# Four graph layers on one core: the first layer, graph attention over edges, moved into the fused loop of the second and third

## The chip, the cores and the metric

The kernel runs on one core of one Trainium2 chip. The metric is the device time of one execution in microseconds, as the median of several.

## The reference

x holds 64 graphs of 128 nodes with 256 features. Four layers follow each other, each of the form `x = x + layer(relu(layernorm(x)))`. All use the same adjacency matrix `adj` (128 x 128).

```
# layer 1 (GAT): edge scores, softmax over nodes, ELU
h = einsum('bnc,cf->bnf', x, W)
e = leaky_relu(s1[:, :, None] + s2[:, None, :], 0.2) * mask     # s1 = h a1, s2 = h a2
y = elu(softmax(e) @ h + beta * h)
# layer 2: attention of 8 heads, masked by adj, with q, k, v and output projections
# layer 3 (GRU), three steps: a = adj h; z, r = sigmoid(...); hv = tanh(a W5 + (r h) U5); h = (1-z) h + z hv
# layer 4: (adj x) weight + bias
```

## The kernel before

All of x stays in SBUF (`x_res`). The graphs are worked in 16 groups of 4. Every product is done in float16 parts, high and low: `product` (L53) issues three matmuls per block of the contraction, so an operand first has to be split. ScalarE writes the high part, VectorE or GpSimd the low part.

There are four stages, each a `Block` of its own with a barrier between: `load_constants` splits the weights, `gat_layer` is layer 1, `attention_and_gates` is layers 2 and 3 in one fused loop, `conv_layer` is layer 4. In `gat_layer` a five-stage software pipeline works on groups `ahead`, `norm`, `front`, `mid` and `back`, and TensorE also does the transposes, in float32 (L516, L523).

In the fused loop a body has three slots. In each slot one GRU step runs: slot 1 step 0 of group g, slots 0 and 2 steps 1 and 2 of group g-1. Between the pieces of a step stand the side places of the attention, `side(0)` to `side(8)`: even places up to 6 score one graph (`score_graph`), the odd ones and 8 are `others(now, 0)` to `others(now, 4)`, which mix, project out and project q (place 3), k (place 5) and v (place 8). Groups in attention run ahead: `norm` is g+4, `front` g+3, `now` g+2, `late` g+1, `start` g. Body d works on g = d; bodies -4 to 17 exist, of which 2 to 11 are in the loop (five passes of two bodies), the others are written out.

Each engine executes its own list in order and waits for semaphores. SyncE issues the transposes by DMA (`turn_norm`, `turn_state`, `turn_prob`, `turn_mixed`), one queue. On TensorE a body begins with `neighbours` (A times the state, into `a_ps`), `gate_from_h`, then a place, `gates_from_a` (the reset gate's product, and behind its tanh `r_ready` the update gate's), `turn` of an ended group, a place, `candidate`, a place. `side_ps` are four PSUM banks: bank 0 is also `mix_ps`, bank 1 `out_ps`, banks 2 and 3 `front_ps` for q, k and v. `normed` and `att_rows` are single buffers that all normalisations or rows of the attention go through.

In the lines of the trace: `mid_a_ps<-adjT,mid_rows` is `neighbours`; `mid_side_ps<-mid_kT,mid_qT` scores; L865 is `normalise`, L878 `a_low`, L946 the low part of q or k, L1041 `change` (candidate minus state), L1141 `rows_high`, L1163 the reset gate's tanh.

Of the kernel before, what the change touches and what calls it, by code (L numbers as in the profile page):

```python
# [17 lines left out]
F32 = mybir.dt.float32  # L18
# [6 lines left out]
P = 128  # L25
# [50 lines left out]

def load_constants(nc, sem, dram, k):

    with ExitStack() as ctx:
# [30 lines left out]
        def _(sp):  # L110
# [6 lines left out]
            sp.dma_start(k.beta[:], dram["beta"]).then_inc(small_in, 16)  # L117
            sp.dma_start(raw[:, 2:RAW_SLOTS, :], view[:, 2:RAW_SLOTS, :]).then_inc(weights_in, 16)

            sp.dma_start(k.x[:, group(0), :], dram["x"].rearrange("b n d -> n b d")[:, group(0), :]).then_inc(k.x_in, 16)  # L120

        @block.vector
        def _(dve):
# [52 lines left out]
            step(dve.tensor_tensor(k.attn_bias[:, 0, :], crow[:], rows[:, ROWS["bo"], :], ALU.add))  # L176

# [66 lines left out]
def gat_layer(nc, sem, dram, k):  # L244

    with ExitStack() as ctx:
        def sb(name, shape, dt=F32):
            return ctx.enter_context(nc.sbuf_tensor("gat_" + name, shape, dt))

        def ps(name, shape):  # L250
            return ctx.enter_context(nc.psum_tensor("gat_" + name, shape, F32))

        class s:
            settled = sem("gat_settled")
            stats = sb("stats", [P, GROUP, 6])
# [12 lines left out]
        row_sum = sb("row_sum", [P, GROUP])
        inv_sum = sb("inv_sum", [P, GROUP])
        probT = sb("probT", [P, 2, GROUP, NODES], F16)  # L270
        y = sb("y", [P, GROUP, FEATURES])
        y_neg = sb("y_neg", [P, GROUP, FEATURES])
        y_exp = sb("y_exp", [P, GROUP, FEATURES])

        hT_ps = ps("hT_ps", [P, CHUNKS, TOKENS])
        e_ps = ps("e_ps", [P, GROUP, NODES])
        wh_ps = ps("wh_ps", [P, GROUP, FEATURES])
        probT_ps = ps("probT_ps", [P, GROUP, NODES])
        att_ps = ps("att_ps", [P, GROUP, FEATURES])

        x_in = k.x_in
        moments_ready = sem("gat_moments_ready")
        rstd_step = sem("gat_rstd_step")
        shift_step = sem("gat_shift_step")
        normed_ready = sem("gat_normed_ready")
        hT_turned = sem("gat_hT_turned")
        hT_hi = sem("gat_hT_hi")
        hT_lo = sem("gat_hT_lo")
        e_ready = sem("gat_e_ready")
        e_copied = sem("gat_e_copied")  # L290
        leaky_ready = sem("gat_leaky_ready")
        masked_ready = sem("gat_masked_ready")
        max_ready = sem("gat_max_ready")
        shifted_ready = sem("gat_shifted_ready")
        prob_ready = sem("gat_prob_ready")
        sum_step = sem("gat_sum_step")
        wh_ready = sem("gat_wh_ready")
        wh_hi = sem("gat_wh_hi")
        beta_wh_ready = sem("gat_beta_wh_ready")
        wh_lo = sem("gat_wh_lo")  # L300
        probT_turned = sem("gat_probT_turned")
        probT_hi = sem("gat_probT_hi")
        probT_lo = sem("gat_probT_lo")
        att_ready = sem("gat_att_ready")
        y_ready = sem("gat_y_ready")
        y_neg_ready = sem("gat_y_neg_ready")
        y_exp_ready = sem("gat_y_exp_ready")
        y_pos_ready = sem("gat_y_pos_ready")
        x_step = sem("gat_x_step")
        block = ctx.enter_context(nc.Block())  # L310

        def pipeline(eng, body):

            def step(i, j):
                body(i, i - 1, i - 2, i - 3, i - 4, j)
            body(0, None, None, None, None, 1)
            body(1, 0, None, None, None, 0)
            body(2, 1, 0, None, None, 1)  # L320
            body(3, 2, 1, 0, None, 0)
            step(4, 1)
            step(5, 0)
            with eng.Fori(3, GROUPS // 2) as pairs:
                step(pairs * 2, 1)
                step(pairs * 2 + 1, 0)
            n = GROUPS
            body(None, n - 1, n - 2, n - 3, n - 4, 1)
            body(None, None, n - 1, n - 2, n - 3, 0)
            body(None, None, None, n - 1, n - 2, 1)  # L330
            body(None, None, None, None, n - 1, 0)

        def later(g):

            return not isinstance(g, int) or g > 0
# [1359 lines left out]
```

## Time and profile before

| what | us |
|---|---|
| median of three runs (1495.73 to 1499.22) | 1495.74 |
| the profiled execution | 1495.08 |
| its span | 1493.2 |
| TensorE / VectorE busy | 1196.5 / 1031.8 |
| ScalarE / GpSimd busy | 872.3 / 838.6 |
| share of the 16 DMA engines, dynamic queue | 34.1% |

The span is the part of the execution that the profiler records. "Busy" counts the time in which an engine works on an instruction; idle time of an engine that no other waits for costs nothing. The granted clock is the share of TensorE's 2.4 GHz that the throttle let through; 0.5 is 1.2 GHz.

### The profile page before, as it was taken

The numbers are of one execution on the slowest core, as the hardware profiler recorded it, in microseconds if no ns is written. First come the engines' busy times: TensorE is split into PE (matmuls) and PEld (weight loads), VectorE is DVE, ScalarE is ACT, GpSimd is POOL, SyncE is SP. The second block draws the span as 40 slices with busy tenths as digits, with TensorE's granted clock in tenths as the row PEclk, the third lists the DMA queues.
The fourth block names the chain that finished last, engine by engine and source line by source line (L and its number), as shares of the span: only waits on it lengthen the run. The fifth ranks groups of instructions, "written<-read, shape, count | busy, mean of one in ns | idle before, by whom it ended". The sixth has DMA issues, their size and how long they took to land. (4 is left out here: it accounts for less than half of the span.)

```text
span 1493.2 us, 30740 instructions
## 1 busy us (share of the span) xinstructions
PE 1196.5 (80%) x10406; PEld 707.0 (47%) x10406; DVE 1031.8 (69%) x2806; ACT 872.3 (58%) x1771; POOL 838.6 (56%) x779
## 2 busy tenths in 40 slices
PE   0777772555798989999898999989898999995476
PEld 0555551233454555455455545545554554542465
DVE  6788984456658686685768668576776655542897
ACT  1676772444575666657566665757566574442574
POOL 3365663144555666555566655566665566442585
PEclk9998996766999999999999999999999999998799
DMA  4420000244364434534433453443345443110022
GB/s 141 133 71 0 0 1 15 46 75 83 57 100 75 68 65 79 83 65 82 79 65 64 80 82 65 82 79 65 64 79 92 69 68 68 29 29 15 29 97 101
DMA packets 322419, 98.44 MB, mean 66 GB/s; under 512 B 301936, under 2 KB 322160, under 8 KB 322288
## 3 DMA queue, kind: packets, MB, share of 16 engines
q1 hardware_dynamic: 322288, 96.70, 34.1%
q8 instruction: 81, 1.33, 0.4%
q14 instruction: 50, 0.41, 0.1%
HBM read 12.79 MB, written 8.39 MB: 14 GB/s over the span
## 5 line engine op out<-in xcount | busy, mean ns | idle before, releaser
L61 PE MATMUL mid_gate_ps<-mid_aT,w_split 128*128 128x512 f16 x1152 | 261.9, 380 | 28.0 <-ACT mid_r L1163 27.5
L1052 POOL TENSOR_TENSOR mid_rh<-mid_r,mid_rh 128x512 f16<-128x512 f32 x96 | 109.6, 1162 | 140.9 <-ACT mid_rh L1169 140.9
L61 PEld LDWEIGHTS mid_gate_ps<-mid_aT,w_split 128*128 128x128 f16 x1152 | 107.9, 98 | 167.9 <-ACT mid_r L1163 42.5
L916 DVE CUSTOM_DVE_ANT_0 mid_score<-mid_side_ps,mask_bias 128x128 f32<-128x128 f32 x512 | 114.2, 285 | 89.6 <-PE mid_side_ps L1381 66.9
L1074 POOL TENSOR_TENSOR mid_prob<-mid_score,mid_prob 128x512 f16<-128x512 f32 x128 | 153.2, 1217 | 25.5 <-ACT mid_prob L1203 25.5
L1194 ACT ACTIVATE mid_score<-mid_score,mid_row_min 128x128 f32<-128x128 f32 x512 | 160.5, 391 | 11.2 <-DVE mid_row_min L916 11.1
L1041 POOL TENSOR_TENSOR mid_new<-mid_new,mid_h 128x512 f32<-128x512 f32 x96 | 121.7, 1280 | 46.6 <-ACT mid_new L1148 46.0
L1046 POOL TENSOR_TENSOR mid_hT<-mid_h,mid_hT 128x512 f16<-128x512 f32 x64 | 72.7, 1157 | 133.7 <-ACT mid_hT L1158 133.7
L61 PE MATMUL mid_a_ps<-mid_aT,w_split 128*128 128x512 f16 x576 | 134.1, 383 | 11.5 <-DVE x_res L905 11.5
L61 PE MATMUL mid_a_ps<-mid_rh,w_split 128*128 128x512 f16 x576 | 132.3, 379 | 4.3 <-POOL mid_rh L1052 4.3
L61 PE MATMUL mid_gate_ps<-mid_hT,w_split 128*128 128x512 f16 x576 | 133.9, 383 | 0.0
L878 DVE TENSOR_TENSOR mid_aT<-mid_a_ps,mid_aT 128x512 f16<-128x512 f32 x96 | 64.8, 689 | 88.0 <-ACT mid_aT L1153 88.0
L61 PE MATMUL mid_side_ps<-mid_att_hT,w_split 128*128 128x512 f16 x384 | 97.2, 407 | 23.4 <-DMA mid_att_hT<-mid_att_rows 19.8
L1169 ACT CAST mid_rh<-mid_r 128x512 f16<-128x512 f32 x96 | 57.3, 616 | 96.2 <-DVE mid_r L885 96.2
L1148 ACT ACTIVATE mid_new<-mid_a_ps,bias_h 128x512 f32<-128x512 f32 x96 | 64.4, 682 | 62.1 <-PE mid_a_ps L61 62.1
L1080 POOL TENSOR_TENSOR mid_mixed_split<-mid_mixed,mid_mixed_split 128x256 f16<-128x256 f32 x64 | 47.3, 739 | 91.9 <-ACT mid_mixed_split L1210 91.9
L935 DVE TENSOR_TENSOR x_res<-x_res,mid_side_ps 128x256 f32 (+1 forms) x64 | 26.7, 417 | 99.6 <-PE mid_side_ps L61 99.2
L61 PE MATMUL mid_a_ps<-adjT,mid_rows 128*128 128x128 f16 x1152 | 75.8, 223 | 21.1 <-DMA mid_rows<-mid_hT 12.6
L61 PEld LDWEIGHTS mid_a_ps<-mid_rh,w_split 128*128 128x128 f16 x576 | 55.4, 98 | 75.2 <-POOL mid_rh L1052 10.1
L61 PEld LDWEIGHTS mid_a_ps<-mid_aT,w_split 128*128 128x128 f16 x576 | 54.5, 99 | 76.2 <-DVE x_res L905 15.6
L885 DVE SCALAR_TENSOR_TENSOR mid_r<-mid_r,mid_h 128x512 f32<-128x512 f32 x96 | 75.0, 818 | 20.8 <-ACT mid_r L1163 20.8
L893 DVE SCALAR_TENSOR_TENSOR mid_new<-mid_z,mid_new 128x512 f32<-128x512 f32 x96 | 72.5, 794 | 15.6 <-POOL mid_new L1041 15.6
(145 smaller groups left out, 2679.6 us busy)
## 6 DMA issues: line engine op xcount, KB each, us to landing
x_res<-in_x SPq DMA_DIRECT2D x16, 512.0 KB, 3.8
out<-x_res SPq DMA_DIRECT2D x16, 512.0 KB, 2.9
raw_weights<-in_weights SPq DMA_DIRECT2D x1, 3328.0 KB, 15.0
mid_probT<-mid_prob SPq DMA_TRANSPOSE x64, 4.6
mid_mixedT<-mid_mixed_split SPq DMA_TRANSPOSE x64, 2.5
rows<-in_rows SPq DMA_DIRECT2D x1, 512.0 KB, 4.1
mid_rows<-mid_hT SPq DMA_TRANSPOSE x32, 5.1
raw_weights<-in_weights SPq DMA_DIRECT2D x1, 256.0 KB, 2.8
```

The costliest lines, as they stand in the source:

```text
L61: last = pe.matmul(out, stationary(a, c), moving(b, c), start=start and c == 0 and n == 0, stop=stop and c == chunks - 1 and n == len(PART ...
L878: dve.tensor_tensor(aT[:, LO, c, :], a_ps[:, c, :], aT[:, HI, c, :], ALU.subtract).then_inc(a_lo, 1)
L885: dve.scalar_tensor_tensor(r[:, c, :], r[:, c, :], 1.0, step.st.h[:, c, :], ALU.add, ALU.mult).then_inc(rh_full, 1)
L893: dve.scalar_tensor_tensor(new[:, c, :], z[:, c, :], 1.0, new[:, c, :], ALU.add, ALU.mult).then_inc(gated_ready, 1)
L916: last = dve.tensor_tensor_reduce(score[x.parity][:, 4 * h + i, :], side_ps[:, i, nodes(h)], k.mask_bias[:, 0, :], -scale, FAR, ALU.add, A ...
L1041: pool.tensor_tensor(new[:, c, :], new[:, c, :], step.st.h[:, c, :], ALU.subtract).then_inc(change_ready, 1)
L1046: pool.tensor_tensor(step.st.hT[:, LO, c, :], step.st.h[:, c, :], step.st.hT[:, HI, c, :], ALU.subtract).then_inc(h_lo, 1)
L1052: pool.tensor_tensor(rh[:, LO, c, :], r[:, c, :], rh[:, HI, c, :], ALU.subtract).then_inc(rh_lo, 1)
L1074: pool.tensor_tensor(prob[x.parity][:, LO, heads(h), :], score[x.parity][:, heads(h), :], prob[x.parity][:, HI, heads(h), :], ALU.subtract ...
L1148: act.activation(new[:, c, :], a_ps[:, c, :], ACT.Tanh, bias=k.bias_h[:, c:c + 1]).then_inc(new_ready, 1)
L1169: act.copy(rh[:, HI, c, :], r[:, c, :]).then_inc(rh_hi, 1)
L1194: last = act.activation(score[x.parity][:, i, :], score[x.parity][:, i, :], ACT.Exp, scale=-1.0, bias=row_min[:, x.parity, i:i + 1])
```

## The change

`gat_layer` is gone. Its work is part of the fused loop, now `graph_layers`, whose body has three more groups: `load` (g+7, the DMA of x), `fresh` (g+6, normalisation and the edge scores), `mid` (g+5, softmax over edges and h W) and `norm` (g+4, as before, but with the end of layer 1 ahead of it). Bodies -6 to 17 exist; 2 to 7 are in the loop (three passes), since the written-out tail begins at `GROUPS - 8`.

The normalised rows are transposed by DMA (`turn_fresh`, `turn_edges`) and no longer on TensorE. `h_full` is `normed` under another shape and `gat_rows` is `att_rows`: both are shared with the attention's norm, with waits. The edge scores use PSUM bank 0 (`edge_ps`), h W and the mixing banks 2 and 3 (`wide_ps`), which are also `front_ps`. The -1 of the ELU is put into `attn_bias` in the setup. x's first load is issued ahead of the large weights.

On TensorE a body has `transformed` (h W of `mid`) at place 1, v's projection at place 7 (the eighth) and `edges` of `fresh` and `mix_edges` of `mid` at place 8 (the ninth).

```diff
+            def edges(at):
+                pe.wait_ge(gat_hT_in, (at.index + 1) * 16)
...
+                product(pe, edge_ps, lambda a, c: k.attn_vecs[:, a, 1, c, :], lambda m, c: gat_hT[:, m, :, c, :],
+                        stop=False, loose=True)
+                for b in range(GROUP):
+                    last = product(pe, edge_ps[:, b, :], lambda a, c: gat_hT[:, a, b, c, :],
+                                   lambda m, c: k.attn_vecs[:, m, 0, c, :], start=False, loose=True)
+                last.then_inc(edge_sum, 1)
+            def transformed(at):
+                if at.from_group(1):
+                    pe.wait_ge(y_ready, at.index * GROUP)
...
+            def mix_edges(at):
+                pe.wait_ge(gat_probT_in, (at.index + 1) * 16)
+                pe.wait_ge(wh_lo, (at.index + 1) * 2)
...
@@ score_graph
+                if now.mid and i == 0:
+                    pe.wait_ge(edge_ready, now.mid.index + 1)
+                if now.norm and i == 0:
+                    pe.wait_ge(y_ready, (now.norm.index + 1) * GROUP)
+                if now.mid and i == 1:
+                    pe.wait_ge(wh_lo, (now.mid.index + 1) * 2)
@@ others
+                if now.fresh and i == 4:
+                    if now.mixing(3):
+                        pe.wait_ge(mixed_ready, now.mixing(3).n + 1)
+                    edges(now.fresh)
...
+                if now.mid and i == 0:
+                    transformed(now.mid)
+                if now.mid and i == 4:
+                    if f:
+                        pe.wait_ge(v_lo, (f.index + 1) * CHUNKS)
+                    mix_edges(now.mid)
-                if f and i == 4:
+                if f and i == 3:
                     pe.wait_ge(k_lo, (f.index + 1) * CHUNKS)
                     project_v(f)
@@ VectorE
+            def layer_out(at):
+                dve.wait_ge(gat_inv_ready, at.index + 1)
...
+                    dve.scalar_tensor_tensor(y[:, b, :], wide_ps[:, b, :], gat_inv[:, b:b + 1], y[:, b, :],
+                                             ALU.mult, ALU.add).then_inc(y_ready, 1)
...
+                dve.scalar_tensor_tensor(xg, y[:], 0.0, xg, ALU.max, ALU.add).then_inc(x_relu, 1)
...
-                if now.now:
-                    v_low(now.now)
+                if now.mid:
+                    edge_max(now.mid)
                 if step:
                     a_low(step)
+                if now.norm:
+                    layer_out(now.norm)
...
+                if now.mid:
+                    wh_low(now.mid)
+                    edge_mask(now.mid)
                 renorm(now, 0)
+                if now.fresh:
+                    fresh_stats(now.fresh)
@@ GpSimd
+                if now.norm:
+                    add_layer(now.norm)
...
+                if now.fresh:
+                    fresh_rstd(now.fresh)
...
+                if now.mid:
+                    edge_low(now.mid)
...
+                if now.fresh:
+                    fresh_low(now.fresh)
@@ ScalarE
+            def wh_high(at):
+                if at.from_group(1):
+                    act.wait_ge(mixed_in, at.index * 2)
+                    act.wait_ge(gat_done, at.index)
...
+            def layer_exp(at):
+                act.wait_ge(x_relu, at.index + 1)
+                act.activation(y[:], y[:], ACT.Relu, scale=-1.0).then_inc(y_neg, 1)
+                act.wait_ge(y_neg, at.index + 1)
+                act.activation(y[:], y[:], ACT.Exp, scale=-1.0).then_inc(y_exp, 1)
@@ pipeline
-            for d in range(-4, 2):
+            for d in range(-6, 2):
                 body(Body(0, d))
-            with eng.Fori(1, (GROUPS - 4) // 2) as pairs:
+            with eng.Fori(1, (GROUPS - 8) // 2) as pairs:
```

TensorE at the end of a body in the loop, before: the last rows of slot 2, from the z products to the loop's edge.

```order
L61 MATMUL mid_side_ps<-mid_v,mid_probT 128x33 x24
L61 MATMUL mid_side_ps<-w_split,mid_mixedT 128x256 x6
L61 MATMUL mid_a_ps<-mid_aT,w_split 128x512 x12
L61 MATMUL mid_a_ps<-mid_rh,w_split 128x512 x12
L61 MATMUL mid_side_ps<-w_split,mid_att_hT 128x256 x24
```

The same place with the change.

```order
L61 MATMUL mid_side_ps<-mid_v,mid_probT 128x33 x24
L61 MATMUL mid_side_ps<-w_split,mid_mixedT 128x256 x6
L61 MATMUL mid_side_ps<-w_split,mid_att_hT 128x256 x24
L61 MATMUL mid_a_ps<-mid_aT,w_split 128x512 x12
L61 MATMUL mid_a_ps<-mid_rh,w_split 128x512 x12
L61 MATMUL mid_side_ps<-mid_gat_hT,attn_vecs 128x512 x6
L61 MATMUL mid_side_ps<-attn_vecs,mid_gat_hT 128x128 x24
L61 MATMUL mid_side_ps<-mid_gat_wh,mid_gat_probT 128x256 x12
```

v's projection went ahead of the candidate's products, and the edge scores of one group and the mixing of another stand behind them.

ScalarE in slot 0 of a body in the loop, before: from the high part of a (L1153) to the reset state's.

```order
L1153 CAST mid_aT<-mid_a_ps 128x512 x2
L1203 CAST mid_prob<-mid_score 128x512 x2
L1141 ACTIVATE mid_rows<-mid_normed 128x512 x2
L1210 CAST mid_mixed_split<-mid_mixed 128x256
L1163 ACTIVATE mid_r<-mid_gate_ps,bias_r 128x512 x2
L1169 CAST mid_rh<-mid_r 128x512 x2
```

The same place with the change, where L1085 is the high part of a, L1095 the reset tanh and L1101 the reset state's high part.

```order
L1031 ACTIVATE mid_gat_edge<-mid_side_ps 128x512
L1085 CAST mid_aT<-mid_a_ps 128x512 x2
L1071 ACTIVATE mid_gat_y<-mid_gat_y 128x1024
L1073 ACTIVATE mid_gat_y<-mid_gat_y 128x1024
L1135 CAST mid_prob<-mid_score 128x512 x2
L1023 ACTIVATE mid_rows<-mid_normed 128x512 x2
L1142 CAST mid_mixed_split<-mid_mixed 128x256
L1095 ACTIVATE mid_r<-mid_gate_ps,bias_r 128x512 x2
L1101 CAST mid_rh<-mid_r 128x512 x2
L1066 CAST mid_gat_wh<-mid_side_ps 128x512
L1067 ACTIVATE mid_gat_y<-mid_side_ps,beta 128x512
```

The two steps of the ELU's exponential (L1071, L1073) stand between the high part of a and the reset tanh, and the four of `wh_high` follow the reset state (two are shown).

VectorE at the start of a body in the loop with the change: what comes ahead of the state's normalisation (L641).

```order
L660 TENSOR_TENSOR mid_gat_edge<-mid_gat_edge,mid_side_ps 128x512
L712 TENSOR_TENSOR mid_aT<-mid_a_ps,mid_aT 128x512 x2
L695 SCALAR_TENSOR_TENSOR mid_gat_y<-mid_side_ps,mid_gat_inv,mid_gat_y 128x256 x4
L700 SCALAR_TENSOR_TENSOR x_res<-mid_gat_y,x_res 128x1024
L641 TENSOR_SCALAR mid_normed<-x_res,mid_gru_moments,mid_gru_rstd 128x256 x4
```

Before, only v's low part (two instructions) and `a_low` stood there; the maximum over the edge scores, y and the addition to x are new.

## Rows read from the trace of the kernel before

**Rows 1.** Windows view; engines' busy us (and instructions), then granted clock, DMA share, GB/s.

```profile
34.37:246.88 212.51, 143.04 (x1248) 112.20 (x1248) 173.85 (x369) 141.34 (x240) 123.24 (x112) 0.94 0.13 38
246.88:400.59 153.71, 86.48 (x852) 49.42 (x853) 85.97 (x337) 70.31 (x171) 53.61 (x55) 0.70 0.35 63
464.40:1114.31 649.91, 599.59 (x5243) 326.60 (x5241) 470.57 (x1361) 410.17 (x881) 396.02 (x362) 1.00 0.43 74
811.95:834.50 22.55, 22.55 (x200) 12.17 (x193) 13.23 (x49) 16.87 (x38) 16.66 (x16) 1.00 0.52 78
```

**Rows 2.** Waits of TensorE, bodies in the loop: us in total, times, longest.

```profile
PE mid_gate_ps L61 <- ACT mid_r L1163: 18.9, 20, 1.9
PE mid_side_ps L61 <- DVE mid_row_min L916: 11.0, 10, 1.2
PE mid_a_ps L61 <- issue: 7.8, 4, 2.2
PE mid_a_ps L61 <- DVE x_res L905: 7.4, 10, 0.8
```

**Rows 3.** Groups by line, first layer: busy us, mean ns, idle before.

```profile
L473 ACT ACTIVATE gat_normed<-x_res,gat_neg_mean,gat_rstd 128x256 f32 (+1 forms) x56 | 29.0, 594 | 15.0 <-POOL gat_neg_mean L241 14.3 <-DMA x_res<-in_x 0.3
...
L416 POOL TENSOR_TENSOR x_res<-x_res,gat_y_exp 128x1024 f32 (+1 forms) x10 | 23.5, 2353 | 0.0
...
L221 DVE BATCH_NORM_STATS2 gat_stats<-x_res 128x6 f32 (+1 forms) x59 | 20.6, 412 | 3.7 <-DMA x_res<-in_x 3.1 <-PEq L79 0.6
...
L387 DVE SCALAR_TENSOR_TENSOR gat_y<-gat_att_ps,gat_inv_sum,gat_beta_wh 128x256 f32<-128x256 f32 x44 | 18.3, 478 | 3.3 <-DVE gat_inv_sum L376 2.0 <-POOL x_res L434 1.3
...
L448 ACT ACTIVATE gat_beta_wh<-gat_wh_ps,beta 128x512 f32<-128x512 f32 x24 | 16.5, 687 | 9.4 <-DVE gat_y L387 7.2 <-PE gat_wh_ps L61 1.3 <-issue 0.8
...
L233 POOL TENSOR_TENSOR gat_rstd<-gat_var_eps,minus_half 128x4 f32<-128x4 f32 x14 | 14.2, 1016 | 1.1
...
L486 ACT ACTIVATE gat_y_neg<-gat_y 128x1024 f32<-128x1024 f32 x11 | 11.8, 1069 | 0.0
L492 ACT ACTIVATE gat_y_exp<-gat_y_neg 128x1024 f32<-128x1024 f32 x10 | 10.9, 1087 | 0.0
```

**Rows 4.** Line L357, whole program: duration ns min/median/max.

```profile
L357 DVE SCALAR_TENSOR_TENSOR gat_e_leaky<-gat_e_raw x16: 679/692/2860, 49.0 to 224.2; 128x512 f32<-128x512 f32 x16
```

**Rows 5.** The page's DMA issues: KB each, us to landing.

```profile
mid_att_hT<-mid_att_rows SPq DMA_TRANSPOSE x16, 4.4
```

**Rows 6.** Timeline of TensorE, start of the first layer: start us, us.

```profile
43.81 2.74 PE L61 MATMUL gat_e_ps<-gat_hT,attn_vecs 128*128 128x512 f16 x6 [1.42 <-DVE gat_hT L392]
46.35 2.04 PE L61 MATMUL gat_e_ps<-attn_vecs,gat_hT 128*128 128x128 f16 x24
...
49.11 2.78 PE L61 MATMUL gat_wh_ps<-w_split,gat_hT 128*128 128x256 f16 x24
```

**Rows 7.** Timeline of TensorE, first scores of bodies -2 and 0.

```profile
277.18 0.83 PE L1381 MATMUL mid_side_ps<-mid_kT,mid_qT 32*128 32x128 f16 x24 [5.31 <-DVE mid_v L953]
...
354.03 0.83 PE L1381 MATMUL mid_side_ps<-mid_kT,mid_qT 32*128 32x128 f16 x24 [5.19 <-issue]
```

**Rows 8.** Timeline of TensorE, body 7.

```profile
790.16 1.50 PE L61 MATMUL mid_a_ps<-adjT,mid_rows 128*128 128x128 f16 x24
...
799.31 2.76 PE L61 MATMUL mid_gate_ps<-mid_aT,w_split 128*128 128x512 f16 x12 [1.92 <-ACT mid_r L1163]
```

**Rows 9.** Timeline of VectorE, body 7.

```profile
793.03 4.11 DVE L865 TENSOR_SCALAR mid_normed<-x_res,mid_gru_moments,mid_gru_rstd 128x256 f32 x4
...
837.27 1.40 DVE L946 SCALAR_TENSOR_TENSOR mid_kT<-mid_side_ps,bias_k,mid_kT 128x512 f16<-128x512 f32 x2
```

**Rows 10.** Timeline of GpSimd, body 7.

```profile
791.84 2.50 POOL L1041 TENSOR_TENSOR mid_new<-mid_new,mid_h 128x512 f32<-128x512 f32 x2
```

**Rows 11.** Timeline of ScalarE, body 7.

```profile
797.23 1.15 ACT L1141 ACTIVATE mid_rows<-mid_normed 128x512 f16<-128x512 f32 x2 [3.91 <-DVE mid_normed L865]
```

More of the change, by code:

```diff
@@ L730, in __init__ @@
                 self.before = [step(g.shift(-1), 2), self.steps[0], self.steps[1]]
+                self.load = one(g.shift(7))
+                self.fresh = one(g.shift(6))
+                self.mid = one(g.shift(5))
                 self.norm = one(g.shift(4))
@@ L835, in body @@
                     turn_state(now.before[2])
+                if now.fresh:
+                    turn_fresh(now.fresh)
                 if now.scored(2):
@@ new lines, in edge_total, with wh_low @@
+            def edge_total(at):
+                dve.wait_ge(edge_exp, at.index + 1)
+                dve.reduce_sum(row_sum[:], edge[:], AX).then_inc(sum_ready, 1)
+                dve.wait_ge(sum_ready, at.index + 1)
+                if at.from_group(1):
+                    dve.wait_ge(y_ready, at.index * GROUP)
+                dve.reciprocal(gat_inv[:], row_sum[:]).then_inc(gat_inv_ready, 1)
+            def wh_low(at):
+                for i in range(2):
+                    part = slice(2 * i, 2 * i + 2)
+                    dve.wait_ge(beta_ready, at.index * 2 + i + 1)
+                    dve.tensor_tensor(wh[:, LO, part, :], wide_ps[:, part, :], wh[:, HI, part, :], ALU.subtract).then_inc(wh_lo, 1)
@@ L1016, in body @@
                 if now.norm:
+                    dve.wait_ge(gat_done, now.norm.index + 1)
+                    settle(dve, s)
                     for b in range(GROUP):
@@ L1103, in body @@
                     change(now.before[1])
+                if now.fresh:
+                    fresh_rstd(now.fresh)
                 if now.start:
@@ L1122, in body @@
                     h_low(now.before[2])
+                if now.fresh:
+                    fresh_low(now.fresh)
                 if now.norm:
@@ L1293, in body @@
                         act.wait_ge(att_hT_in, now.norm.index * HT_DMAS)
+                    if now.fresh:
+                        act.wait_ge(gat_hT_in, (now.fresh.index + 1) * 16)
                     rows_high(att, now.norm, att_rows)
@@ L1428, in others @@
                         pe.wait_ge(v_lo, f.index * CHUNKS)
+                    if now.mid:
+                        pe.wait_ge(wh_lo, (now.mid.index + 1) * 2)
                     project(f, "q", q_ready)
@@ L1653, in build @@
         load_constants(nc, sem, dram, k)
-        for layer in (gat_layer, attention_and_gates, conv_layer):
+        for layer in (graph_layers, conv_layer):
             layer(nc, sem, dram, k)
```

470 lines of the change are left out of this document (197 added, 273 removed).

## The prediction

> **What bounds the kernel now.** I read the busy time by stretches first [rows 1]. The first layer alone holds 212.5 us (34.37 to 246.88), with no engine near full: VectorE 173.9, TensorE 143.0. Then the fused loop fills for 153.7 us, TensorE busy 86.5 of it, its granted clock 0.70. In the ten bodies from 464.40 to 1114.31 TensorE is busy 599.6 of 649.9 us: 65.0 us a body, 5.0 of them idle, and VectorE, ScalarE and GpSimd are busy 47, 41 and 40. So the loop is bound by TensorE, and the first layer by a chain that goes round all engines. Work that moves from the first layer's stretch into the loop comes free as far as it fits into the filling bodies, and is paid in every full one. The waits of TensorE say what it waits for: the reset gate's tanh, 18.9 us in twenty times, longest 1.9, then VectorE's masks and copies of x, and four loop edges of 7.8 us together [rows 2].
>
> **What goes, what comes.** The chain up to the start of body 1 (its first neighbour product is at 400.6, the end of the second stretch of rows 1) becomes seven bodies, -6 to 0, that begin at 34.4 plus 0.3 for the added setup instruction. Bodies 12 to 17 and the convolution keep their instructions. The move of x's first load ahead of the weights costs nothing I can see: both are in flight together and the setup does other work; without that cover it would be its own few microseconds.
>
> **The filling bodies.** Durations of the parts [rows 3]: ScalarE's normalising ReLU 0.52 each (29.0 over 56), a 512-wide PSUM read 0.69, the two 1024-wide steps of the exponential 1.07 and 1.09; VectorE's y 0.42 each back to back (18.3 over 44), statistics 0.35; GpSimd's 1024-wide add 2.35, its power 1.02. VectorE's 512-wide step with two SBUF inputs takes 0.69 at the median [rows 4], so the new ReLU-and-add over 1024 is put at 1.3. A transpose of 16 blocks lands 4.4 after its issue [rows 5]; 4.7 with the wait around it. On TensorE the edge scores took 2.74 and 2.04 us after idling, and the 24 products of W directly behind them 2.78 [rows 6]: the first run is at the 1.2 GHz level, the last at 2.4.
> Body -6: statistics 1.8, GpSimd 1.7, ReLU 2.1, cast 1.0, low part 2.4 (as the add), transpose 4.7, edges 4.6: 18.5. Body -5: leaky ReLU and maximum 1.4, high and low parts of wh to 4.7, mask 1.2, statistics 1.9, then GpSimd 1.7, and from there ReLU to edges as before (14.8), mixing 1.3: 26. From body -4 on, y 1.0, ReLU-and-add 1.3, exponential 2.1 and GpSimd's add 2.4 stand before ScalarE may write y and wh again (`gat_done`): 31. Body -3 adds q, k and v, half of it beside that chain: 32. Bodies -2 and -1 took 76.9 us together before (277.18 to 354.03) [rows 7]. Each now has the scores of graph 1 behind `wh_lo`, which ends 10 us after the body's start, and behind it the mask, the statistics of the fresh group (3 us): 9 and 7 us, minus the v chain at the body's end, plus edges and mixing: 45 and 48. Body 0 took 46.6 and gets 6.7, 1.0 and 4.2 more: 59. Sum 259.5, so body 1 starts at 294, **107 us earlier**.
>
> **A full body.** t is counted from the first neighbour product, whose thirds began at 0, 21.8 and 44.3 us (790.16, 811.95, 834.50) [rows 1, 8].
> TensorE's own part: 24 products of W 2.8, six 512-wide ones 1.4 (half of the 2.76 for twelve), 24 of 128 columns 1.4 (the neighbour product's 1.50, the last one's tail left out), twelve of 256 1.4: **6.9**. The v projection only changes places.
> First third. VectorE's `a_low` ends at 2.9, where the normalising begins [rows 9]. Now y comes behind it and is done at 4.6; the first scores wait for it (`y_ready`) and start at 4.75. Before, they followed two products that end at 4.0: +0.75. Then it does the ReLU-and-add to 6.1 and normalises to 7.5. That normalising took 4.11 before, in four instructions, while GpSimd ran its subtraction, 1.7 to 4.2 [rows 9, 10]; now it falls behind it. ScalarE, which took rows of the state at 797.23 (7.1) after a wait of 3.91 [rows 11], now has the exponential first, 6.2 to 8.3, the high part of a probability to 9.4, rows to 10.5 and the reset tanh's first half to 11.5. TensorE is done with the reset products at 7.9 and has 3.7 us to wait, where it had 1.92 in this body, and some 1.4 in the mean: twenty waits in ten bodies are 1.9 a body [rows 2], the middle one's share being 0.4 to 0.5. That is +2.3. The waits for x's copies (7.4 over ten, 0.7) and for most of the masked scores (11.0 over ten) [rows 2] are then covered by W's products: -1.4. With 0.3 at the next neighbours the third grows by 2.75 + 0.75 + 2.3 - 1.4 + 0.3 = 4.7.
> Middle third. ScalarE is busy 16.9 of the 22.5 us from 811.95 to 834.50 [rows 1] and gets the edge exponential 1.3 and cast 0.6, the fresh ReLU 2.1 and cast 1.0: 5.0, so 21.9. The 1.9 ahead of the reset tanh cost 0.7 of wait; the rest ends before TensorE, whose 22.5 us hide it. +0.9 in all. Without the slack every further microsecond of ScalarE is one of the body.
> Last third. `k_low` ends at 838.7 [rows 9], and the scores of graph 3 need it and begin then, so ScalarE's delay ahead of it passes on: +0.5. The second wait on r +0.2. Edges and mixing 4.15: +4.8.
> Sum **10.4**. GpSimd gets 8 us (add, power, low parts) and VectorE 9, both still under 60 of 75. SyncE's queue gets two transposes and a load: the fresh transpose stands before `turn_prob` of graph 2, whose data come later anyway.
> Nine bodies (1 to 9) pay 10.4: 94. Body 10 has no fresh group, 7; body 11 only adds a layer, 3. The loop has 3 passes instead of 5, so two edges fewer, 7.8 over 4 each [rows 2]: -4. **+100.**
>
> **Bounds.** What no row shows is how waits add up in a full body. From below: the new products enter the 5.0 us idle and delay nothing, 6.9 - 1.5 = 5.4. From above: 6.9, the exponential on the path to the tanh (2.2) and all 5.0 of ScalarE in the middle third, 14. I take 10.4, which lies nearest to the chain written out; the ends are 54 and 140 us over ten bodies. For the filling, each body at the lower clock is 4 us more at most, 24 us; each could also be 2 shorter.
>
> **A rule against the change.** VectorE's step with two SBUF inputs ran in 0.68 to 2.86 us for the same shape, median 0.69 [rows 4], so once, beside other work, four times as long. The Trainium skill (Advanced Engine Details and Errata, GPSIMD Details) says that GpSimd shares a read and a write interface with VectorE and conflicts with its two-port modes and with two SBUF inputs. By that rule the new ReLU-and-add, at 4.8, suffers if GpSimd's subtraction (to 4.2) is late. It would then take double: 1.3 us more in twelve bodies, on the path to the tanh, 16 us in all, 1504.
>
> **The forecast** is 1495.1 (the profiled execution; the median of three is 1495.7, its span 1493.2) - 107 + 100 = **1488 us**, 0.5% less. A difference under 0.3%, 4.5 us, is about what a measurement can't tell from none. Its own range is 1472 to 1500, from 9 to 11.5 us a body. Chance 0.47.
>
> **Rivals.** *The reset tanh decides* (slower). `layer_exp` is ahead of it on ScalarE and itself waits for VectorE's ReLU-and-add; with that doubled, and the middle third's ScalarE late by 1, a body grows by 12.7: 12 x 1.3 + 9 x 1.0 = +25, 1513 us (a step that took double is in [rows 4]). It decides from 11.2 us of growth per body on, where the 107 are used up. For it: ScalarE has little slack there, y, ReLU and exponential are in sequence. Against it: GpSimd is idle from 4.2 to 8.4. Chance 0.25. *The waits absorb the work* (faster): TensorE's new 2.8 us stand behind the tanh, and later engines get ahead while the edges run, so that z waits no longer than now and a body grows by 8: 10 x 2.4 less, 1464 us. For it: 5.0 us idle a body, and new work of TensorE gives every other engine time. Against it: the scores are right behind `y_ready`. Chance 0.20. *The filling is slow*: all early products at the lower clock, and body 1 starts at 312: 1506 us. For it the 0.70 now; against it W's products directly behind the edges. Chance 0.08.
>
> **Range and chances.** 1462 to 1518 holds 8 in 10: it takes in both chief rivals and cuts the ends of the bounds. The forecast's case gives 0.27 faster, 0.15 the same, 0.05 slower, the slow filling 0.02 the same and 0.06 slower; with the others faster is 0.47, same 0.17, slower 0.36.
>
> **What would show it.** Body 1's first neighbour product at 294 (285 to 306); the loop's bodies at 75.4 (74 to 76.5); z's products waiting 3.7 us for the tanh in the first third; first scores 0.7 later; in the middle third ScalarE busy nearly throughout. It is wrong if scores or neighbours wait longer than 1 us for anything named here as hidden, a DMA above all, or if bodies -2 and -1 take over 100 us.

## The result: slower by 1.6 percent

The changed kernel takes 1522.07 us (median of 4, 1521.05 to 1523.01), the kernel before, run beside it, 1497.48 (4 runs): a ratio of 1.0163 with a 95% interval of 1.0143 to 1.0183. The profiled execution is 1521.57 us, with a span of 1519.8, against 1495.08 before. That is 26.5 us more where 7 less were forecast, and above the range, which ended at 1518.

### The profile after

Windows of the changed kernel: engines' busy us and instructions, then granted clock, DMA share, GB/s. The rows are the filling, the bodies 1 to 10, bodies 2, 3 and 8, the three thirds of body 8, and the first third of body 7.

```profile
34.37:301.11 266.74, 137.04 (x1278) 85.93 (x1279) 134.34 (x516) 132.11 (x281) 101.79 (x105) 0.77 0.37 72
301.11:1066.04 764.93, 685.15 (x5865) 388.13 (x5862) 545.72 (x1616) 493.79 (x1044) 479.71 (x424) 0.96 0.45 78
373.37:449.15 75.78, 68.32 (x592) 38.53 (x590) 55.50 (x164) 49.76 (x106) 48.86 (x44) 0.98 0.47 78
449.15:528.05 78.90, 68.25 (x592) 38.39 (x590) 56.06 (x164) 49.73 (x105) 51.37 (x46) 0.98 0.46 82
841.81:917.05 75.24, 68.09 (x592) 38.52 (x590) 55.25 (x163) 49.72 (x105) 48.91 (x44) 0.98 0.48 82
841.81:869.76 27.95, 22.47 (x197) 12.36 (x195) 22.44 (x61) 14.88 (x30) 11.99 (x11) 0.94 0.40 65
869.76:893.58 23.82, 22.71 (x192) 12.12 (x193) 14.61 (x51) 21.12 (x48) 20.00 (x21) 1.00 0.50 86
893.58:917.05 23.47, 22.91 (x205) 14.04 (x204) 18.20 (x51) 13.72 (x28) 16.92 (x15) 1.00 0.56 96
764.09:794.43 30.34, 23.54 (x197) 13.36 (x194) 22.64 (x61) 14.79 (x30) 11.90 (x10) 0.89 0.36 64
```

Body 1 begins at 301.11 instead of 400.59: 99.5 us earlier (107 forecast). A full body behind the loop takes 75.24 us, as forecast (75.4). But the bodies 2 to 7, which the loop holds, come to 468.4 us (373.37 to 841.81), 78.1 each: body 2 takes 75.78, body 3 with the edge behind it 78.90, and the other four between 77.7 and 79.0. Against rows 1, TensorE's granted clock over the bodies fell from 1.00 to 0.96, and the fall sits in the first thirds (0.94, and 0.89 in body 7).

Waits of TensorE in the bodies 1 to 10: us in total, times, longest.

```profile
PE mid_gate_ps L61 <- ACT mid_r L1095: 46.3, 30, 3.1
PE mid_side_ps L61 <- DVE mid_row_min L750: 9.3, 9, 1.3
PE mid_a_ps L1340 <- DVE mid_h L731: 8.7, 8, 2.3
PE mid_a_ps L61 <- issue: 6.3, 2, 3.2
PE mid_side_ps L1368 <- DVE mid_gat_y L695: 6.3, 9, 0.8
```

Against [rows 2]: the reset tanh's wait is up from 18.9 to 46.3, with about 3 us of it in every first third; two loop edges cost 6.3, where four cost 7.8; the waits for `mid_h` (the transposes) and for `mid_gat_y` (the first scores) are new.

TensorE in the first third of body 8, then of body 7 (start, length, waits in brackets):

```profile
841.81 1.50 PE L61 MATMUL mid_a_ps<-adjT,mid_rows 128*128 128x128 f16 x24
846.69 0.52 PE L1368 MATMUL mid_side_ps<-mid_kT,mid_qT 32*128 32x128 f16 x24 [0.79 <-DVE mid_gat_y L695]
852.80 4.23 PE L61 MATMUL mid_gate_ps<-mid_aT,w_split 128*128 128x512 f16 x12 [2.89 <-ACT mid_r L1095]
857.71 1.26 PE L1340 MATMUL mid_a_ps<-identity,mid_h 128*128 128x128 f32 x8 [0.69 <-DVE mid_h L731]
860.00 0.77 PE L61 MATMUL mid_side_ps<-mid_v,mid_probT 128*128 128x33 f16 x24 [1.03 <-DVE mid_row_min L750]
...
775.18 2.76 PE L61 MATMUL mid_gate_ps<-mid_aT,w_split 128*128 128x512 f16 x12 [3.14 <-ACT mid_r L1095]
780.19 1.72 PE L1340 MATMUL mid_a_ps<-identity,mid_h 128*128 128x128 f32 x8 [2.25 <-DVE mid_h L731]
783.35 1.44 PE L61 MATMUL mid_side_ps<-w_split,mid_mixedT 128*128 128x256 f16 x6
784.59 4.23 PE L61 MATMUL mid_side_ps<-w_split,mid_gat_hT 128*128 128x256 f16 x24
```

z's twelve products took 2.76 us in [rows 8], behind 1.92 of idling. Behind 2.89 they take 4.23: a stretch at the lower level, 1.2 GHz. In body 7 z's products run at 2.76 behind a wait of 3.14; TensorE then idles another 2.25 ahead of the transposes, and what is slow are these (1.72), the output products (1.44; 0.81 in body 8) and W's, 4.23 instead of 2.78. The transposes start at 15.9 us into the body in one and 16.1 in the other, since they wait for VectorE's renewed state. So a slow stretch ahead of the transposes is covered, and one behind them is paid: that is 2.4 us, the 30.34 against 27.95 above.

VectorE, then ScalarE and GpSimd, at the same place of body 8:

```profile
846.38 1.23 DVE L700 SCALAR_TENSOR_TENSOR x_res<-mid_gat_y,x_res 128x1024 f32<-128x1024 f32 x1 [0.15 <-DVE mid_gat_y L695]
847.52 1.38 DVE L641 TENSOR_SCALAR mid_normed<-x_res,mid_gru_moments,mid_gru_rstd 128x256 f32<-128x256 f32 x4
851.38 3.04 DVE L706 SCALAR_TENSOR_TENSOR mid_rows<-mid_normed,mid_rows 128x512 f16<-128x512 f32 x2 [2.48 <-ACT mid_rows L1023]
854.34 2.71 DVE L727 SCALAR_TENSOR_TENSOR mid_new<-mid_z,mid_new 128x512 f32<-128x512 f32 x2
...
847.64 1.06 ACT L1071 ACTIVATE mid_gat_y<-mid_gat_y 128x1024 f32<-128x1024 f32 x1 [3.70 <-DVE x_res L700]
850.72 1.14 ACT L1023 ACTIVATE mid_rows<-mid_normed 128x512 f16<-128x512 f32 x2
852.06 1.25 ACT L1095 ACTIVATE mid_r<-mid_gate_ps,bias_r 128x512 f32<-128x512 f32 x2
...
849.96 2.34 POOL L935 TENSOR_TENSOR x_res<-x_res,mid_gat_y 128x1024 f32<-128x1024 f32 x1 [5.63 <-ACT mid_gat_y L1073]
852.26 3.16 POOL L948 TENSOR_TENSOR mid_prob<-mid_score,mid_prob 128x512 f16<-128x512 f32 x2
```

The exponential stands ahead of the high rows (L1023) on ScalarE, and so VectorE idles 2.48 us; then VectorE's low rows and renewal run beside two steps of GpSimd. The tanh is late, and so is a second chain, VectorE's. The experiments ask which counts.

### The profile page after: what moved, and what is told of

Same layout as the page of the kernel before. It is cut to its first block and busy times, and to the rows that moved or that the text cites. A ratio compares the mean times of both kernels' runs of the same rounds, so it can differ in the third digit from the quotient of the medians.

```text
span 1519.8 us, 29673 instructions
## 1 busy us (share of the span) xinstructions
PE 1200.7 (79%) x10214; PEld 696.6 (46%) x10214; DVE 982.3 (65%) x2871; ACT 876.6 (58%) x1803; POOL 849.8 (56%) x779
## 5 line engine op out<-in xcount | busy, mean ns | idle before, releaser
L61 PE MATMUL mid_gate_ps<-mid_aT,w_split 128*128 128x512 f16 x1152 | 280.1, 397 | 55.8 <-ACT mid_r L1095 55.8
L61 PEld LDWEIGHTS mid_gate_ps<-mid_aT,w_split 128*128 128x128 f16 x1152 | 111.1, 101 | 209.5 <-ACT mid_r L1095 75.9
L948 POOL TENSOR_TENSOR mid_prob<-mid_score,mid_prob 128x512 f16<-128x512 f32 x128 | 158.3, 1257 | 7.2 <-ACT mid_prob L1135 7.2
L1101 ACT CAST mid_rh<-mid_r 128x512 f16<-128x512 f32 x96 | 57.5, 619 | 131.3 <-DVE mid_r L719 131.3
L935 POOL TENSOR_TENSOR x_res<-x_res,mid_gat_y 128x1024 f32<-128x1024 f32 (+1 forms) x16 | 37.5, 2343 | 128.3 <-ACT mid_gat_y L1073 128.3
L727 DVE SCALAR_TENSOR_TENSOR mid_new<-mid_z,mid_new 128x512 f32<-128x512 f32 x96 | 81.6, 888 | 15.6 <-POOL mid_new L890 15.6
L719 DVE SCALAR_TENSOR_TENSOR mid_r<-mid_r,mid_h 128x512 f32<-128x512 f32 x96 | 79.1, 860 | 15.7 <-ACT mid_r L1095 14.5
L769 DVE TENSOR_TENSOR x_res<-x_res,mid_side_ps 128x256 f32<-128x256 f32 (+1 forms) x64 | 26.6, 416 | 96.4 <-PE mid_side_ps L61 95.5
```

The lines of the kernel that those rows point to most:

```text
L61: last = pe.matmul(out, stationary(a, c), moving(b, c), start=start and c == 0 and n == 0, stop=stop and c == chunks - 1 and n == len(PART ...
L719: dve.scalar_tensor_tensor(r[:, c, :], r[:, c, :], 1.0, step.st.h[:, c, :], ALU.add, ALU.mult).then_inc(rh_full, 1)
L727: dve.scalar_tensor_tensor(new[:, c, :], z[:, c, :], 1.0, new[:, c, :], ALU.add, ALU.mult).then_inc(gated_ready, 1)
L948: pool.tensor_tensor(prob[x.parity][:, LO, heads(h), :], score[x.parity][:, heads(h), :], prob[x.parity][:, HI, heads(h), :], ALU.subtract ...
L1101: act.copy(rh[:, HI, c, :], r[:, c, :]).then_inc(rh_hi, 1)
```

## The experiments

Each version ran beside the kernel before on the same chip; the ratios are to that.

### The exponential behind the tanh (e1)

```
 ScalarE: a_high, layer_exp, prob_high, rows_high, mixed_high, reset, rh_high
       -> a_high, prob_high, rows_high, mixed_high, reset, layer_exp, rh_high
 GpSimd:  change, add_layer, prob_low, mixed_low -> change, prob_low, mixed_low, add_layer
```

> The ELU's exponential stands behind the reset gate's tanh on ScalarE (where it now sits idle for 7.3 us before the reset state's high part), and GpSimd's addition behind its two low parts. Theory A (the exponential on the path to the tanh causes the wait of 2.9 to 3.1 us ahead of z's products, and the lower clock behind that wait makes them 4.2 to 5.3 us instead of 2.8): the wait falls by 2.1 to about 1, z's products run in 2.8, and twelve bodies give back some 3.3 each, 1522 to 1482 us. Theory B (rows of the state or GpSimd's work beside VectorE then hold the tanh or the masks as long): 1510 or more.

1462.28 us (1461.94 to 1467.39), ratio 0.9781 [0.9758, 0.9804]: 60 us off the changed kernel, more than expected, and 2.2% faster than the kernel before. Windows of body 8 and of the first third of body 9, then TensorE and VectorE in body 8:

```profile
803.03:874.13 71.10, 66.24 (x592) 38.23 (x590) 53.43 (x163) 49.74 (x106) 47.99 (x44) 1.00 0.52 86
874.13:897.94 23.81, 20.63 (x197) 12.10 (x195) 20.60 (x61) 14.91 (x31) 11.06 (x11) 1.00 0.51 77
```

```profile
812.58 2.76 PE L61 MATMUL mid_gate_ps<-mid_aT,w_split 128*128 128x512 f16 x12 [1.45 <-ACT mid_r L1095]
815.18 1.04 PE L1341 MATMUL mid_a_ps<-identity,mid_h 128*128 128x128 f32 x8
...
811.15 1.29 DVE L706 SCALAR_TENSOR_TENSOR mid_rows<-mid_normed,mid_rows 128x512 f16<-128x512 f32 x2 [0.76 <-ACT mid_rows L1023]
812.36 1.76 DVE L727 SCALAR_TENSOR_TENSOR mid_new<-mid_z,mid_new 128x512 f32<-128x512 f32 x2
```

The body loses 4.1 us, all in the first third. z's wait shrank by only 1.44 of it. VectorE's chain has the rest: its low rows start 8.12 us into the body instead of 9.57, and its two steps take 3.05 instead of 5.75. That is 1.45 and 2.70, together the 4.15 by which the mixing begins earlier (14.04 instead of 18.19). TensorE's slow stretch (the clock is 1.00 now) and its wait at the transposes went too, but inside that span. The place of three instructions, on ScalarE and GpSimd, was enough to turn the sign of the whole change. ScalarE's part of the edit was not run alone.

### The parts of that gain (e7, e5)

e7 leaves ScalarE and GpSimd as they are and puts VectorE's renewal ahead of the low rows:

```
-                if now.start:
-                    rows_low(gru, now.start, streams[now.g.parity].rows)
                 if before:
                     renew(before)
+                if now.start:
+                    rows_low(gru, now.start, streams[now.g.parity].rows)
```

> The changed kernel with one edit on VectorE: the renewal of the state (L727, L731) goes ahead of the low part of the recurrence's rows (L706), into the 2.48 us for which VectorE waits for ScalarE's high part. ScalarE's and GpSimd's orders stay, so z's products still wait about 2.9 us for the reset tanh. Theory D (behind the late tanh VectorE is a second chain of its own: the transposes wait 0.69 us for the renewed state and the mixing behind them 1.03 us for the masked minima): both waits shrink or go, about 1.7 us in each of 12 bodies and up to 3.3 in the bodies beside the loop's edges, so 1498 to 1503 us, the z wait still 2.9 and its products still slow. Theory Z (all that the move of the exponential gave back came with the z wait alone): 1520 to 1524 us.

1483.49 us (1481.45 to 1486.24), ratio 0.9918 [0.9892, 0.9944]: 38.6 us off, nearly twice what Theory D gave, with the tanh as late as ever:

```profile
830.88 4.39 PE L61 MATMUL mid_gate_ps<-mid_aT,w_split 128*128 128x512 f16 x12 [2.89 <-ACT mid_r L1095]
835.06 1.14 PE L1340 MATMUL mid_a_ps<-identity,mid_h 128*128 128x128 f32 x8
836.04 0.76 PE L61 MATMUL mid_side_ps<-mid_v,mid_probT 128*128 128x33 f16 x24
```

Both waits behind z are gone; a first third is 25.90 (819.89 to 845.79). So Theory Z falls: VectorE's order alone gives most of it, and already turns the sign. Bodies 8 and 9 lose 2.0 and 2.3 us, those in the loop 2.5 to 5.4.

e5 moves GpSimd's addition alone, behind its low part of r times h.

> The changed kernel with one edit on GpSimd alone: the first layer's addition to x (L935, 2.34 us) goes behind the low parts of the probability, the mixed values and r times h. ScalarE's order stays, so the reset tanh is as late as in the changed kernel. VectorE's low rows (3.04 us) and renewal (2.71) ran beside that addition and the low part of the probability (3.16); in the run with the exponential behind the tanh they took 1.29 and 1.76. Theory G (the overlap with GpSimd is what lengthens VectorE's chain): with the addition gone from there the two steps take 1 to 2 us less, the transposes' wait (0.69) and part of the mixing's (1.03) go, 1505 to 1513 us. Theory A (the place of the exponential ahead of the tanh is the cause, GpSimd's order is not): 1518 to 1525 us.

1529.7 us (1528.1 to 1533.32), ratio 1.022 [1.0189, 1.0252]: 8 us slower, outside both. VectorE and TensorE in the body that starts at 929.61:

```profile
939.17 2.26 DVE L706 SCALAR_TENSOR_TENSOR mid_rows<-mid_normed,mid_rows 128x512 f16<-128x512 f32 x2 [2.48 <-ACT mid_rows L1023]
941.36 1.75 DVE L727 SCALAR_TENSOR_TENSOR mid_new<-mid_z,mid_new 128x512 f32<-128x512 f32 x2
...
946.06 0.77 PE L61 MATMUL mid_side_ps<-mid_v,mid_probT 128*128 128x33 f16 x24 [1.03 <-DVE mid_row_min L750]
958.75 1.53 PE L61 MATMUL mid_a_ps<-adjT,mid_rows 128*128 128x128 f16 x23 [3.02 <-ACT mid_new L1080]
```

The mechanism of Theory G is there: without the addition beside them the two steps take 4.01 instead of 5.75 us, and the mixing begins 16.45 us into the body instead of 18.19. The clock is not what did it: z's products took 2.76 us in this body and 4.36 in the next, and the mixing began at 16.45 in both. But ScalarE may not write y before the addition is done, waits 4.16 us for it, and its candidate tanh is late: the next third waits 3.02 us. A new wait took the place of the old.

### Is the slow stretch a cost of its own? (b2)

The kernel before with one added line on ScalarE, ahead of the reset tanh: `act.copy(spare[:], k.w[:, 0, 0:4, :])`.

> The kernel before with one added instruction of ScalarE in each body that starts a group: a copy of 128x1024 values into an unused tile, right ahead of the first third's reset tanh, about 1.1 us. It lengthens the z wait of the first third from 1.9 to about 3.0 us and touches nothing else. Theory C (behind a wait of 2.9 us z's twelve products run at a lower granted clock, 4.2 instead of 2.76 us, as they do in the changed kernel, and this is a cost of its own): 1.1 + 1.5 = 2.6 us in each of some 12 bodies, 1524 to 1535 us, and the granted clock of a first third falls from 1.00 to about 0.94. Theory W (a wait costs its length): 1.1 us in each of 15 bodies, 1510 to 1515 us, z's products at 2.76.

1501.69 us (1498.37 to 1505.75), ratio 1.0033 [1.0016, 1.005]: under both theories. TensorE, z's products of body 2, then body 7:

```profile
477.94 2.76 PE L61 MATMUL mid_gate_ps<-mid_aT,w_split 128*128 128x512 f16 x12 [2.87 <-ACT mid_r L1164]
...
803.45 4.45 PE L61 MATMUL mid_gate_ps<-mid_aT,w_split 128*128 128x512 f16 x12 [2.87 <-ACT mid_r L1164]
807.73 1.04 PE L1362 MATMUL mid_a_ps<-identity,mid_h 128*128 128x128 f32 x8
808.61 0.76 PE L61 MATMUL mid_side_ps<-mid_v,mid_probT 128*128 128x33 f16 x24
```

In body 7 the lower clock follows the longer wait, as Theory C has it (4.45 us; the third's granted clock fell from 1.00 to 0.92), and so it does in bodies 5, 9, 11 and 12. In bodies 2 and 3 it does not, behind the same 2.87. Its price is not Theory C's either: the third of body 7 is 22.25 us against 21.79 in [rows 1, 8], since the mixing had waited for VectorE's minima anyway, and now doesn't. 2.6 us late on TensorE, 0.46 paid. The thirds of bodies 2 and 3 are 21.79, as before: there the later tanh cost nothing, and the 0.46 goes with the slow products. A late tanh costs only what VectorE's chain does not cover.

### The loop (e3, b1)

Both fused loops written out: `for d in range(-6, GROUPS + 2): body(Body(0, d))`, and the same from -4 in the kernel before.

> All 24 bodies written out, no loop. Theory L (two loop edges of 3.2 us idle, and behind each the neighbour products at the lower clock, are why bodies 3 to 7 take 78.7 us where bodies 8 and 9 take 75.2): bodies 3 to 7 fall to 75.2 to 76, 15 us less, 1507 us. Rival (written-out code costs as much in fetching, or the clock falls for another reason): within 4 us of 1522.

> The kernel before with its fused loop written out, as the changed kernel had it in the run without a loop: the control for that run, and the kernel against which an unrolled version is to be compared. Theory L1 (an edge costs what the waits of TensorE show: four edges of 1.95 us, less 1.1 us of z wait that each takes over): 3 to 8 us less than before, 1488 to 1493 us. Theory L2 (an edge costs as much here as in the changed kernel, some 6 to 9 us each): 24 to 36 us less, 1460 to 1472 us.

e3: 1503.32 us, ratio 1.0052 [1.0033, 1.007], 19 us off the changed kernel and 4 below the 1507 of Theory L. Every body from 2 to 9 takes 75.2. b1: 1493.25, ratio 0.9992 [0.9973, 1.0011]: nothing that can be told. The loop costs 19 us in one kernel and hardly anything in the other. In the changed kernel an edge is 3.13 us, and the clock behind it is low. The first third of body 4, behind an edge, and that of body 5, behind none:

```profile
528.05 2.71 PE L61 MATMUL mid_a_ps<-adjT,mid_rows 128*128 128x128 f16 x24 [3.13 <-issue]
...
528.05:559.34 31.29, 25.05 (x194) 14.88 (x195) 22.12 (x61) 14.78 (x30) 9.38 (x7) 0.84 0.33 56
606.73:634.96 28.23, 23.47 (x196) 12.92 (x194) 22.55 (x61) 14.79 (x30) 11.90 (x10) 0.88 0.42 75
```

Two edges explain 6.3 of the 19. Most of the rest is slow stretches that fall where nothing covers them: first thirds of 31.29, 30.98 and 30.34 us in bodies 4, 6 and 7, against 27.95 in e3. What moves the stretch was not settled. Body 7 has no edge ahead of it; and in e1, with edges of 3.10 and 3.29 us, the neighbours behind them took 1.51 and the clock over bodies 1 to 10 was 1.00.

### Less work for TensorE (e2), and ScalarE's middle third (e4)

e2 computes the first layer's products with one of the three partial products each. e4 puts ScalarE's edge exponential and cast behind the middle third's second probability.

> The first layer's products take one of their three partial products, so the result leaves out the low parts there; everything else of that layer stays. Theory P (TensorE's added 6.9 us a body are paid in full, beside waits that stay): a body shrinks by 4.6 us, and with the filling 55 to 60 us are gone, 1465 us. Theory W (the added work of the other engines sets the body): waits grow as the products shrink, a body loses under 2.5 us, 1495 us or more.

> ScalarE's edge exponential and cast (1.9 us) stand behind the middle third's reset tanh and casts, no longer ahead of it. If they cause the wait of 1.1 us ahead of z's products in the middle third (0.43 in the other bodies and before), it falls to 0.4 and eleven bodies give 0.7 each, 8 us: 1514. Rival: ScalarE is full in that third, so the delay only moves to the candidate's tanh and the next neighbours: within 3 us of 1522.

e2: 1485.41, ratio 0.9933 [0.9913, 0.9952], 37 us off: between its theories. 704 products fewer, but TensorE's waits in its bodies 1 to 10 moved instead of going:

```profile
PE mid_gate_ps L61 <- ACT mid_r L1095: 46.2, 30, 3.1
PE mid_a_ps L61 <- ACT mid_new L1080: 20.4, 19, 1.8
PE mid_side_ps L1368 <- DVE mid_gat_y L695: 13.1, 10, 3.1
```

e4: 1535.79, ratio 1.0259 [1.0242, 1.0277], 14 us slower, against both expectations. Its middle third is 23.43 (23.82 in the changed kernel), but its last third 24.29 (23.47): the scores wait for `mid_kT`, 8.7 us over nine. Body 1 begins at 308.08, 7 us later, where, as I read it, the edge exponential is part of the filling's chain. And the slow stretch lies behind the transposes more often: W's products are slow in all of the bodies 2 to 8, whose first thirds take 30.1 to 31.2 us. Body 8 (30.36, against 27.95) is one of them, behind the loop and with no edge ahead. So e4 does not say what ScalarE's full middle third costs.

### What the orders are worth (c3, c6, c8, c7, b4, b5)

c3 is e1 without the loop, with VectorE's y ahead of the low part of a:

> The changed kernel with three edits: the exponential of the first layer behind the reset tanh (and GpSimd's addition behind the two low parts), the loop written out, and VectorE's y (L695) ahead of the low part of a (L712). The first edit alone gave 1462 us; in it the loop's two edges still cost 3.1 to 3.3 us each. Theory N (the tanh waits for the normalised rows of the recurrence, and those for y, the ReLU and the normalisation, whose order against the low part of a doesn't matter for their end: the scores no longer wait 0.79 us, but z waits as much longer): 1452 to 1458 us. Theory Y (the 0.79 us of the scores go and nothing takes their place): 1442 to 1448 us.

1454.67, ratio 0.9723 [0.9694, 0.9752]: Theory N. A body is 71.48 us, 0.4 longer than in e1: one wait of 2.04 replaced 0.79 and 1.45, and from body 4 on brought the slow products back (4.40). Bodies 2 and 3 had them at 2.76 behind the same wait and took 70.82.

c6 drops y's move and has e1, the loop written out, e7's renewal and the reset tanh ahead of the high rows. c8 adds the masked minima ahead of the low rows on VectorE. c7 adds, on TensorE, w5's products ahead of z's in steps 2 and 3.

> The changed kernel with the exponential behind the reset tanh, the loop written out and the renewal early (all three were tried), and one more edit: ScalarE's reset tanh goes ahead of the high part of the recurrence's rows (L1023), for whose normalisation ScalarE waited 4.29 us. The first two edits alone come to about 1455 us, with a first third of 23.8 us: z waits 1.45, the mixing 0.86. Theory Z (TensorE's z wait sets the third): it goes, 1.45 us in each of 11 bodies, and so does part of the 0.86: 1434 to 1440 us. Theory V (VectorE's chain sets it: y, the ReLU, the normalisation, the renewal, the low rows and the masked minima end some 13.6 us into the body whatever the tanh does): the z wait goes and the mixing waits for the minima as much longer, 0.4 us less per body, 1448 to 1453 us.

> The version before this one with VectorE's masked minima (L750) also ahead of the low part of the rows, whose next reader comes some 10 us later. Theory V: the mixing begins 12.1 us into the body instead of 13.6 to 14.0, 1.9 us less than the 1455 us version in each of 11 bodies, 1432 to 1438 us. Theory Z (the tanh decides, VectorE has room): no more than 3 us below the version without it.

> The version before this one with one more edit on TensorE: in the second and third step of a body the candidate's products with a (w5, 2.6 us) go ahead of z's, into the wait for the reset tanh. The waits there are 1.11 and 0.43 us. Theory P (both go and nothing takes their place): 1.54 us in each of 12 bodies and a few in the tail, 16 to 22 us below the version without it. Theory W (the candidate's last products then wait for the low part of r times h instead, which ends no earlier): within 6 us of the version without it.

c6: 1451.15, ratio 0.9684 [0.9668, 0.97]. z's wait is gone from the first third, and the mixing waits 1.13 for the minima: Theory V. c8: 1446.14, ratio 0.9652 [0.9636, 0.9668], 8 to 14 us short of Theory V: the wait went one step further down VectorE's queue.

```profile
800.37 0.77 PE L61 MATMUL mid_side_ps<-mid_v,mid_probT 128*128 128x33 f16 x24
...
806.13 2.76 PE L61 MATMUL mid_a_ps<-mid_aT,w_split 128*128 128x512 f16 x12 [1.71 <-DVE x_res L734]
```

c7: **1440.61** (1440.35 to 1442.91), ratio 0.9619 [0.9603, 0.9635], the fastest version. z never waits now; 5.5 us off c8 is Theory W's end, as 0.4 of the 1.54 a body is kept (70.18).

The same orders in the kernel before: b4 has the renewal and the minima ahead of the low rows, b5 also the tanh first, w5 early and no loop.

> The kernel before with VectorE's order changed alone: the renewal of the state and the masked minima ahead of the low part of the recurrence's rows. There z waits 1.92 us in a first third, the mixing 1.05 for the minima and the candidate 0.80 for x. Theory V (VectorE's chain sets the first third in the kernel before too, as the run with a later tanh suggests, where 2.65 us of longer wait and slower products cost only 0.46): the 1.05 and most of the 0.80 go, 1.5 us in each of 13 bodies, 1472 to 1482 us. Theory Z: 1493 to 1498 us.

> The kernel before with the four order edits that do not belong to the change: the loop written out, the renewal and the masked minima ahead of the low rows, the reset tanh ahead of the high rows, and the candidate's products with a ahead of z's in the second and third step. Only the exponential has no counterpart here. It is the kernel to hold against 1440.6 us, the changed kernel with the same orders. Theory M (moving the layer pays by itself once its exponential doesn't stand ahead of the tanh: the filling gives back 100 us and the bodies then grow by 70.2 less some 63): 1462 to 1475 us. Theory O (the orders gave all of it, and would give the kernel before as much): 1437 to 1448 us.

b4: 1484.28, ratio 0.9907 [0.9891, 0.9924], short of Theory V. b5: 1492.71, ratio 0.9978 [0.9963, 0.9993]: above both its theories. Waits of TensorE in ten bodies of b5:

```profile
PE mid_a_ps L61 <- DVE x_res L900: 21.4, 10, 2.2
PE mid_a_ps L61 <- ACT mid_new L1143: 15.3, 10, 1.8
PE mid_a_ps L61 <- POOL mid_rh L1047: 9.4, 10, 0.9
```

As I read it, with the tanh first the high rows and what follows are late, and the kernel before has no edge products to cover that; no run separates the orders in b5. So the orders are not worth the same everywhere. The best version of the kernel before that was run is b4, and c7 is 44 us below it; against b5, which has the same orders but for the exponential's, it is 52. Moving the layer pays, once what it adds does not hold up the first third. Whether another order would bring the kernel before lower was not tried.

## Why the prediction was wrong

By its steps, in us against the profiled execution before (the sum was -107 + 100 = -7; measured -99.5 + 123.6 + 2.4 = +26.5). The step that failed most is the loop's: two edges fewer were to give back 4 us, and its six bodies were to be straight ones, but they took 78.1 us each.

- **Filling:** 99.5 earlier, not 107. Bodies -2 and -1 took 96.9 us (142.89 to 239.81) where 93 stood. Body 0 took 61.3, not 59. 7.5 of the miss.
- **A full body:** 75.24, forecast 75.4: bodies 8 and 9 behind the loop, and the bodies 2 to 9 of e3. That is luck, since the parts were off and their errors cancelled. The last third grew by 3.4, not 4.8 (23.47 against 20.1 in a body before with no edge behind it), and the middle by 1.3, not 0.9. The first grew by 6.2 (27.95 against 21.79), not 4.7. In that third, the start of z's products moved by 1.84 (forecast 3.05, against a mean wait of 1.4 and not this body's 1.92: z waits 2.89, not 3.7), and the stretch from there to the mixing grew by 2.51 (forecast -0.7). I had W's products cover the wait for the minima, but they stand behind the mixing that waits, and it stayed at 1.03; and I had no term for VectorE's chain behind the late rows. This is the mechanism that the forecast lacked, and e1 and e7 show its size. There was no term either for z's products at the lower clock (4.23), which end before that chain does, nor for the slow stretch behind the transposes, which is what the loop's bodies 4, 6 and 7 pay.
- **The loop:** "two edges fewer" gave -4. The edges came to 6.3 instead of 7.8, and the bodies 2 to 7 with them took 468.4 us, 17.0 more than six of 75.24. Over bodies 1 to 9 and their edges this is 16.2 us of the miss. e3 gives 19 back. Even so e3 is 0.5% slower than the kernel before, where 0.5% less was forecast; the filling and the last bodies make up most of that.
- **Bodies 10 and 11** grew by 8.8 and 6.4 over 65.0, not 7 and 3: 5.2 us. Body 12 and the end, taken as unchanged, 0.9 and 2.4. The last 1.3 of the 33.5 us is that bodies 1 to 11 took 713.7 before (400.59 to 1114.31), not eleven times 65.0.

Of the rivals, *the reset tanh decides* (1513) was nearest, and right that `layer_exp` ahead of it matters: e1 moves it. But e7 leaves the tanh as late and gets 38.6 of the 60 us back. Its price was wrong too: it had the ReLU-and-add doubled by GpSimd, and that step took 1.23 us, at its plain length, as forecast. The overlap came two steps later, on the low rows (3.04 against 1.29 in e1) and the renewal (2.71 against 1.76). e5 ties it to GpSimd: 1.74 us of the 5.75 go when GpSimd's addition does. By the rule of the Trainium skill (Advanced Engine Details and Errata, GPSIMD Details), that GpSimd's interface conflicts with VectorE's steps with two SBUF inputs, the traces agree: both lengthened steps are of that kind. *The waits absorb the work* fell here. That e1 took 1462 us where it had 1464 is chance: there it was the order that did it. Of the signs that the forecast named, body 1's start (301.1 in 285 to 306), the first scores (0.86 later) and ScalarE in the middle third (busy 21.1 of 23.8 us) came. The loop's bodies at 75.4 (74 to 76.5) failed, with one of the six inside, and so did z's wait of 3.7.

## What to carry to other kernels

When work is put into a queue, ask of each engine what stands behind it there and who waits for that; here a 2 us exponential and its addition, ahead of a tanh and of rows, cost 4 us a body, and their place turned 1.6% slower into 2.2% faster. A wait that vanishes on the bounding engine is worth only what the next engine's chain lets through: follow that chain before pricing. And take a loop's bodies as they are, with their edges and the clock behind them, not as a straight body plus an edge.

## What the hardware showed that I had not expected

- The same wait did not always bring TensorE's slow stretch. Behind 2.87 us of idling (b2) z's products ran at 2.76 in bodies 2 and 3 and took 4.42 and 4.45 in bodies 5 and 7; behind 2.04 (c3) they ran at 2.76 in bodies 2 and 3 and took 4.40 in body 8; behind 3.14 they ran at 2.76 in body 7 of the changed kernel, and the slow stretch came after the next idling, of 2.25. In the bodies shown behind 1.92 [rows 8] and 1.45 (e1) there was none.
- A loop edge cost 3.13 us here and 1.95 in the kernel before [rows 2], and the neighbours behind it took 2.71 instead of 1.50; in e1, behind 3.10 us, they took 1.51.
- Beside GpSimd a VectorE step of 1.29 us for two halves took 2.26 (e5), 3.04 (the changed kernel) or 4.25 (e7, where GpSimd's addition took 3.55 instead of 2.34).
